# A decoder layer: part of self-attention's mask moved from TensorE to GpSimd, new orders of issue, one transfer for the maxima's rows

**Profiler page.** The page is one execution under the profiler, slowest core; times in us unless marked ns, Lnnn a source line. Parts: engine busy times, 40 slices in busy tenths (PEclk is TensorE's granted clock), DMA queues, the critical chain, the costliest instruction groups (busy, mean ns, idle before and its releaser), DMA issues. The chain is left out here.

```text
span 3469.0 us, 75242 instructions
## 1 busy us (share of the span) xinstructions
PE 3084.8 (89%) x22162; PEld 2127.0 (61%) x22354; DVE 2388.1 (69%) x5422; ACT 1726.1 (50%) x3331; POOL 755.9 (22%) x1022
## 2 busy tenths in 40 slices
PE   5999999999999999995888888888888399899998
PEld 3666666666666666663555666666665244588887
DVE  3666666666666666663777777777777588777776
ACT  2444444444444444442555555555555178644444
POOL 3211112111111121111222222222222044311111
PEclk9999999999999999996888777778888699999999
DMA  6667677676676776753666556566665178655554
GB/s 86 103 100 104 98 98 104 99 103 100 101 102 99 99 103 98 105 84 72 123 124 121 121 122 125 123 126 124 122 122 120 63 270 305 254 182 190 196 188 145
DMA packets 383696, 444.55 MB, mean 128 GB/s; under 512 B 93712, under 2 KB 309904, under 8 KB 383632
## 3 DMA queue, kind: packets, MB, share of 16 engines
q1 hardware_dynamic: 383632, 443.75, 62.3%
HBM read 146.81 MB, written 117.44 MB: 76 GB/s over the span
## 5 line engine op out<-in xcount | busy, mean ns | idle before, releaser
L430 ACT ACTIVATE probs<-bank 128x512 f32<-128x512 f32 (+2 forms) x896 | 509.9, 570 | 321.4 <-PE bank L337 314.9
L333 PE MATMUL bank<-mask,ident_b 128*128 128x512 bf16 (+2 forms) x1600 | 583.6, 368 | 67.5 <-DVE negmax L475 40.9
L475 DVE TENSOR_REDUCE negmax<-bank 128x2 f32<-128x512 f32 (+2 forms) x896 | 557.1, 645 | 59.0 <-PE bank L337 58.4
L1400 PE MATMUL bank_f<-w2q,hq 128*128 128x256 f32 x2048 | 444.0, 380 | 7.0 <-ACT hq L1415 7.0
L1400 PEld LDWEIGHTS bank_f<-w2q,hq 128*128 128x128 f32 x2048 | 390.3, 191 | 60.4 <-ACT hq L1415 7.1
L959 DVE TENSOR_REDUCE negmax<-bank 128x4 f32<-128x480 f32 x512 | 325.7, 648 | 129.7 <-PE bank L775 129.4
L905 ACT ACTIVATE probs<-bank 120x512 f32<-120x512 f32 x512 | 290.4, 593 | 246.7 <-PE bank L786 243.3
L786 PE MATMUL bank<-qst,kst 99*120 99x256 bf16 x1024 | 249.4, 346 | 109.0 <-DMA qst<-nmT 108.6
L337 PE MATMUL bank<-kst,qst 96*128 96x256 bf16 (+1 forms) x2048 | 333.0, 253 | 13.3 <-issue 9.9
L337 PE MATMUL bank<-qst,kst 99*128 99x256 bf16 (+1 forms) x2048 | 332.3, 253 | 3.9 <-issue 0.2
L333 PEld LDWEIGHTS bank<-mask,ident_b 128*128 128x128 bf16 x1792 | 172.7, 96 | 196.0 <-DVE negmax L475 95.6
(11 more groups left out here) (166 smaller groups left out, 5027.5 us busy)
## 6 DMA issues: line engine op xcount, KB each, us to landing
hidden_scratch<-hid SPq DMA_DIRECT2D x96, 512.0 KB, 2.7
back<-hidden_scratch SPq DMA_DIRECT2D x96, 512.0 KB, 5.2
qst<-part0q SPq DMA_DIRECT2D x192, 130.0 KB, 3.8
kst<-part0k SPq DMA_DIRECT2D x192, 130.0 KB, 4.5
qst<-part0q SPq DMA_DIRECT2D x192, 128.0 KB, 3.8
xT<-in_xT SPq DMA_DIRECT2D x64, 260.0 KB, 2.8
qst<-part1q SPq DMA_DIRECT2D x128, 130.0 KB, 5.0
kst<-part1k SPq DMA_DIRECT2D x128, 130.0 KB, 5.7
```

Of the source, the lines that this page charges most:

```text
L333: nc.tensor.matmul(bank[:, 0:nh * cols], ident_b[:], (mask0, mask1)[t][:, 0:nh, :], start=True, stop=False, skip_group_check=True)
L430: nc.scalar.activation(probs[u][:], e_bank[i % 2][:, 0:nh * cols], ACT.Exp, scale=float(dh) ** -0.5).then_inc(probs_ready, 1)
L475: nc.vector.tensor_reduce(negmax[:, t, h0:h0 + nh], s_bank[i % 2][:, 0:nh * cols].rearrange("p (h k) -> p h k", k=cols), AX.X, ALU.max, ne ...
L1400: last = nc.tensor.matmul(banks[2 + c.parity][:, t * d:(t + 1) * d], hq[j % 2][:, i, t * P:(t + 1) * P], w2q[:, 2 * j + i, :], start=(j + ...
```

**Old kernel.**

| | before |
|---|---|
| median of 3 runs | 3468.25 us |
| the profiled execution's own time | 3470.79 us |
| its span | 3469.0 us |
| TensorE busy (matmul) | 3084.8 us, 89% |
| VectorE busy | 2388.1 us, 69% |
| ScalarE busy | 1726.1 us, 50% |
| GpSimd busy | 755.9 us, 22% |
| mean granted TensorE clock | 0.919 |

**Task.**

```python
def _block_mask(seq_len):
    i = jnp.arange(seq_len)[:, None]
    j = jnp.arange(seq_len)[None, :]
    window = jnp.abs(i - j) <= 32                    # BLOCK_SIZE // 2
    glob = (i < 4) | (j < 4)                         # NUM_GLOBAL
    return window | glob
...
scores = jnp.einsum('bhsd,bhtd->bhst', q, k) * SCALE     # 16 heads of 16
scores = jnp.where(mask[None, None], scores, -jnp.inf)
attn = jax.nn.softmax(scores, axis=-1)
out = jnp.einsum('bhst,bhtd->bhsd', attn, v)
...
x = _layernorm(x + self_attention(x))
x = _layernorm(x + cross_attention(x, ctx_1024))     # the same without a mask, 120 keys
x = _layernorm(x + ffn(x))
```

**Patch.** Self-attention's second pass drops the mask matmul in ten of its fourteen units. GpSimd instead sets the masked probabilities to zero after the exponential, with two `affine_select` a unit, and the values' matmuls wait for these. The four other units keep the matmul, with a new mask tile. The tokens are no longer rolled by four rows (the residual's load and the store are one transfer each in the file's order; the second pass reads queries from column 0 and the second key tile from column 4 on). The orders of all engines are new in both attention layers, and so is the order of SyncE's transfers in cross-attention. The three transfers of the maxima's rows are one, in both layers. The feed-forward layer is as it was.

```diff
+HALF = 32
 E_ORDER = (0, 1, 8, 2, 9, 3, 4, 10, 5, 11, 6, 7, 12, 13)
 PV_AFTER = (5, 8, 10, 14)
+ON_POOL = (0, 1, 2, 3, 4, 5, 6, 8, 10, 11)
-SELF_PE = """s s q0 s e s e q1 s e k0 s e s e wo k1 s e s e s e pv s e s e pv s e s e e pv e nm v pv"""
-SELF_ACT = """q0 e e q1 e p2q k0 e e k1 e p2k e ln e e e e e e e nm"""
-SELF_DVE = """tb s s norm s t2 q0 s q1 s s k0 s k1 s y s s xo s s ta s s v"""
+SELF_PE = """s q0 s s q1 e s e s e k0 e s e s k1 s s e wo e e pv e s s e e pv s e s pv s e e v nm pv"""
+SELF_ACT = """q0 e e e q1 e e k0 p2q k1 e e e e p2k e e e ln e e nm"""
+SELF_DVE = """s tb s q0 s norm s s q1 s s t2 s s k0 y k1 s s ta s s s xo v"""
+SELF_POOL = """resid m m m m m p3q m m m p3k m m neg"""
...
-                    for p in range(3):
-                        sp.dma_start(qst[f.slot][srows + p:srows + p + 1, :, :],
-                                     nmT[p * heads:(p + 1) * heads, :]).then_inc(nm_loaded[f.slot], 16)
+                    sp.dma_start(qst[f.slot][srows:srows + 3, :, :],
+                                 nmT[:]).then_inc(nm_loaded[f.slot], 16)
...
+                    elif kind == "m" and attend is not None:
+                        b, e = attend, ON_POOL[i]
+                        t, h0, nh, cols = unit(E_ORDER[e])
+                        rows, token = ((P - 4, 132), (P, 4))[t]
+                        pr = probs[E_ORDER[e]][0:rows, :].rearrange("p (h c) -> p h c", c=cols)
+                        after, upto = token + HALF + 1, min(cols, token + rows - HALF - 1)
+                        lone_wait(pool, ready, n_const, (probs_ready, b.count(units, e + 1)))
+                        nc.gpsimd.affine_select(out=pr[:, :, after:cols], in_=pr[:, :, after:cols], compare_op=ALU.is_ge, fill=0.0,
+                                                base=token + HALF - after, pattern=[[0, nh], [-1, cols - after]],
+                                                channel_multiplier=1).then_inc(masked, 1)
+                        lone_wait(pool, ready, n_const, (masked, b.count(2 * len(ON_POOL), 2 * i + 1)))
+                        nc.gpsimd.affine_select(out=pr[:, :, 4:upto], in_=pr[:, :, 4:upto], compare_op=ALU.is_ge, fill=0.0,
+                                                base=4 + HALF - token, pattern=[[0, nh], [1, upto - 4]],
+                                                channel_multiplier=-1).then_inc(masked, 1)
...
             def scores_exp(b, e):
                 if e == 0:
-                    pe.wait_ge(nm_loaded[b.slot], (b.turn + 1) * 48)
+                    pe.wait_ge(nm_loaded[b.slot], (b.turn + 1) * 16)
                 wait(pe, probs_ready, b.count(units, e - 1))
-                scores(e_bank[e % 2], E_ORDER[e], False, srows + 3, kst[b.slot], qst[b.slot],
-                       lambda h: h % 8 * 2 + h // 8).then_inc(st_done, 1)
+                t, h0, nh, cols = unit(E_ORDER[e])
+                clear = e in ON_POOL
+                if not clear:
+                    nc.tensor.matmul(e_bank[e % 2][:, 0:nh * cols], ident_b[:], mask2[:, 0:nh, :], start=True, stop=False,
+                                     skip_group_check=True)
+                for i in range(nh):
+                    j = (h0 + i) % 8 * 2 + (h0 + i) // 8
+                    last = nc.tensor.matmul(e_bank[e % 2][:, i * cols:(i + 1) * cols], kst[b.slot][0:srows + 3, j, key0[t]:key0[t] + P],
+                                            qst[b.slot][0:srows + 3, j, 0:cols], start=clear, stop=True, skip_group_check=not clear)
+                last.then_inc(st_done, 1)
             def times_v(b, g):
...
-                pe.wait_ge(probs_ready, b.count(units, PV_AFTER[g]))
+                late = [e for e in range(PV_AFTER[g]) if e not in ON_POOL]
+                pe.wait_ge(masked, b.count(2 * len(ON_POOL), 2 * (PV_AFTER[g] - len(late))))
+                if late:
+                    pe.wait_ge(probs_ready, b.count(units, late[-1] + 1))
...
-CROSS_PE = """x s s e x2t e s q s e s e pv s wo e s e s v pv e e pv nm k pv"""
-CROSS_ACT = """k x e p2k x2t e q e p2q e e e ln e e nm xo"""
-CROSS_DVE = """k s tb s norm s t2 s q s s y s s bn v ta newton peak"""
-CROSS_POOL = """p3k resid p3q neg"""
+CROSS_PE = """s s x s x2t s e e s q e s e wo e s s e pv v e e pv pv nm pv k"""
+CROSS_ACT = """k x p2k x2t e e q e e p2q e e e e ln nm xo"""
+CROSS_DVE = """tb s s k s norm s t2 peak s q s y s s bn v ta newton"""
+CROSS_POOL = """p3k p3q neg resid"""
```

More of the change, by code:

```diff
@@ L117, in unit, with self_attention @@
     return 1, 3 * (u - 8), min(3, 16 - 3 * (u - 8)), 164
-def self_attention(nc, nb, d, heads, xT_in, xr_in, weights, x_out, ident_f, ident_b, mask0, mask1):
+def self_attention(nc, nb, d, heads, xT_in, x_in, weights, x_out, ident_f, ident_b, mask0, mask1, mask2):
     wqk, wv, wo, bqk, bv, bo = weights
@@ L125, in self_attention @@
     srows = NSLOT * dh
+    key0 = (132, 4)
     units = len(E_ORDER)
@@ L195, in self_attention @@
         probs_ready = sem("probs_ready")
+        masked = sem("masked")
         turned = sem("turned")
@@ L273, in _ @@
             pool.wait_ge(ready, n_const)
-            def third(b, i):
-                pool.wait_ge(p2_ready, b.count(2, i + 1))
-                nc.gpsimd.tensor_tensor(part[i][2][:], rest[i][:], part[i][1][:], ALU.subtract).then_inc(p3_ready, 1)
             def step(ahead, new, front, attend, end):
[L280 to L298, removed]
@@ new lines, in step @@
+                for kind, i in numbered(SELF_POOL):
+                    if kind == "resid" and attend is not None:
+                        b = attend
+                        pool.wait_ge(xb_loaded[b.slot], (b.turn + 1) * 16)
+                        nc.gpsimd.tensor_tensor(xb[b.slot][:], xb[b.slot][:],
+                                                b_o[:].unsqueeze(1).broadcast_to([P, qt, d]), ALU.add).then_inc(resid_ready, 1)
+                    elif kind in ("p3q", "p3k") and new is not None:
+                        f = ("p3q", "p3k").index(kind)
+                        pool.wait_ge(p2_ready, new.count(2, f + 1))
+                        nc.gpsimd.tensor_tensor(part[f][2][:], rest[f][:], part[f][1][:], ALU.subtract).then_inc(p3_ready, 1)
+                    elif kind == "m" and attend is not None:
[12 more added lines that the diff above has]
+                                                channel_multiplier=-1).then_inc(masked, 1)
+                    elif kind == "neg" and front is not None:
+                        b = front
+                        pool.wait_ge(s_read, b.count(units, units))
+                        wait(pool, nm_done, b.count(1, 0))
+                        nc.gpsimd.tensor_tensor(nm_parts[:, :, 0, :], negmax[:], ones, ALU.mult).then_inc(nm_step, 1)
+                        pool.wait_ge(nm_step, b.count(4, 1))
+                        nc.gpsimd.tensor_tensor(nm_rest[:], negmax[:], nm_parts[:, :, 0, :], ALU.subtract).then_inc(nm_step, 1)
+                        pool.wait_ge(nm_step, b.count(4, 2))
+                        nc.gpsimd.tensor_tensor(nm_parts[:, :, 1, :], nm_rest[:], ones, ALU.mult).then_inc(nm_step, 1)
+                        pool.wait_ge(nm_step, b.count(4, 3))
+                        nc.gpsimd.tensor_tensor(nm_parts[:, :, 2, :], nm_rest[:], nm_parts[:, :, 1, :], ALU.subtract).then_inc(nm_step, 1)
@@ L325, in project_v, with scores @@
                     for k in range(dk):
-                        last = nc.tensor.matmul(f_bank[0][:, t * d:(t + 1) * d], xT[b.slot][:, k, t * P:(t + 1) * P],
+                        last = nc.tensor.matmul(f_bank[0][:, t * d:(t + 1) * d], xT[b.slot][:, k, key0[t]:key0[t] + P],
                                                 w_v[:, k, :], start=(k == 0), stop=(k == dk - 1))
                 last.then_inc(v_done, 1)
-            def scores(bank, u, first, rows, still, moving, order):
+            def scores(bank, u, still, moving):
                 t, h0, nh, cols = unit(u)
@@ L335, in scores @@
                 for i in range(nh):
-                    j = order(h0 + i)
-                    last = nc.tensor.matmul(bank[:, i * cols:(i + 1) * cols], still[0:rows, j, t * P:(t + 1) * P],
-                                            moving[0:rows, j, wide - cols:wide], start=False, stop=True, skip_group_check=True)
+                    j = h0 + i
+                    last = nc.tensor.matmul(bank[:, i * cols:(i + 1) * cols], still[0:srows, j, t * P:(t + 1) * P],
+                                            moving[0:srows, j, wide - cols:wide], start=False, stop=True, skip_group_check=True)
                 return last
@@ L366, in times_v @@
                         _, h0, _, cols = unit(u)
-                        last = nc.tensor.matmul(o_bank[g // 2][32 * i:32 * i + dh + 1, (g % 2 + 1) * sq - cols:(g % 2 + 1) * sq],
+                        last = nc.tensor.matmul(o_bank[g // 2][32 * i:32 * i + dh + 1, g % 2 * sq:g % 2 * sq + cols],
                                                 v[b.slot][:, t, h, :], probs[u][:, (h - h0) * cols:(h - h0 + 1) * cols],
```

(32 more changed lines are left out.)

13 lines of the change are left out of this document (5 added, 8 removed).

**Estimate beforehand.** TensorE's matmul queue was taken to bound self-attention, while cross-attention was not at TensorE's limit. 3468 less 115 us (self-attention) and 45 us (cross-attention) gave 3308 us, predicted as 3310 us, range 3220 to 3410.

**Outcome.** New time over old: 0.9331, so faster.

The changed kernel takes 3235.95 us (3232.01 to 3239.66 over 4 runs) against 3468.27 us: ratio 0.9331, 95% interval 0.9315 to 0.9347, 232 us less. The profiled execution's own time is 3237.61 us and its span 3235.9 us.

The account below looks back on a forecast made before the run.

Parts of the forecast that it names:

- The matmul queue is the bound in self-attention: Self-attention: TensorE, busy 479.20 of 500 us at clock 1.00, limits the stage at 23.8 us a batch.
- Ten mask matmuls are 2.2 us a batch, and 1.8 us of it is kept: Self-attention: dropping ten mask matmuls saves at most 139 us over 64 batches; 115 us taken as kept.
- GpSimd has room, and most of the waiting hides behind three units: Self-attention: GpSimd needs 16 us of 21.6 a batch; values' matmuls, three units behind, mostly hide the wait for masks.
- the way in which the prediction said the kernel could get slower: Self-attention: late GpSimd masks, TensorE gaps, clock 0.81, over 2 us a batch more than masks give; near 3560 us; slower 0.09.
- In cross-attention the wait for the maxima's rows should go, and the gain is a shorter path: Cross-attention: one transfer and new order end the 1.7 us wait a batch; 0.7 us a batch gained, 45 us.
- if the clock rises as the gap goes, it is more: Cross-attention: a clock rising from 0.81 as the gap goes would gain more than 45 us; no size given.

**Why the prediction was right, and where it was not.**

The prediction was 3310 us with a range of 3220 to 3410 us, faster with a chance of 0.88. The measured 3236 us lies in the range, 74 us under the point and 16 us from its lower end. Both gains were put too low, 115 us for 145 in self-attention and 45 us for 88 in cross-attention. The direction in self-attention was understood; in cross-attention it came out by another way than said, and that this sum still landed in the range is in part luck.

**What caused the result.** In self-attention, 145 of the 232 us, it is masks and orders together: of 2.27 us a batch the new orders give 1.26 without GpSimd's masks, and the masks give 1.01 on top of them, but lose 1.5 without them. In cross-attention, 88 us, it is TensorE's clock: the granted clock rose from 0.81 to 0.89, and the same matmuls kept TensorE busy 12.8 us a batch in place of 14.3. The periods of self-attention, in us a batch (first and last entry: before and after the change):

| orders | ten masks on TensorE | ten masks on GpSimd |
|---|---|---|
| old | 24.02 | 25.52 |
| old, v ahead of the maxima's transposes | 24.30 | 22.89 |
| new | 22.76 | 21.75 |

Every entry but the first also has the change's unrolled tokens and its one transfer for the maxima's rows. What these two are worth by themselves was not run; together with the swap of v they gain nothing (24.30 us).

**"The matmul queue is the bound in self-attention": right.** With the new orders and all masks on TensorE it was busy 500.00 of 500 us. (The prediction's period of 23.8 us is 500 us over a rounded count of 21 batches; it is 24.02 us.)

**"Ten mask matmuls are 2.2 us a batch, and 1.8 us of it is kept": the term was mis-sized, and a second term was missing.** With the new orders the masks' move is worth 22.76 - 21.75 = 1.01 us. Putting ten matmuls of zeros back into the changed kernel cost 1.03 us. Most of the rest of 2.2 us appears as idle time: 0.96 us a batch, of which 0.70 us is the wait for k's last part to land in its stack. Making that part one unit earlier on GpSimd did not end this wait (0.8 us a batch, period 21.96 us, and the values' matmuls waited longer for masks), so what bounds that arrival stays open. The missing term is the orders: without GpSimd's masks they closed the old kernel's 1.0 us of idle time a batch and gave 1.26 us in all. The prediction gave them nothing in self-attention.

**"GpSimd has room, and most of the waiting hides behind three units": right with the new orders only.** The prediction put GpSimd at 16 us a batch with the gaps between its selects, which fits the period, and held that the values' matmuls, three units behind the masks, would hardly wait. GpSimd was busy 313 us in 500, 13.6 us a batch without such gaps, and the values' matmuls waited 1.5 us in 23 batches. But the late result that hurts is another: the maxima's parts, which GpSimd makes after its last mask. With the old orders TensorE stood 1.7 us a batch at their transposes, and self-attention's period rose from 24.02 to 25.52 us: the masks were a loss of 1.5 us a batch. (That kernel took 3474.4 us, ratio 1.0022, only because cross-attention had its new orders and gained about as much.) This is near the way in which the prediction said the kernel could get slower (late masks, gaps on TensorE, a lower clock), and the clock there did fall, to 0.96. One swap, v's projection (eight matmuls, about 2 us) put ahead of these transposes, brought the period to 22.89 us, 2.63 us less. Only 1.3 us of this is idle time (3.2 to 2.0 us a batch); the rest is busy time (22.3 to 20.9 us for the same matmuls), with the clock going from 0.96 to 1.00. So a part of what late masks cost in the old orders was the clock. Without the masks the same swap removed nothing (24.30 us against 24.02 before the change).

**"In cross-attention the wait for the maxima's rows should go, and the gain is a shorter path": the wait went, but the gain is not that.** The step that failed is that idle time would fall. The prediction expected 0.7 us a batch from a gap that closes. TensorE's idle time is 2.60 us a batch before (61.6 of 400 us at a period of 16.87) and 2.71 us after (70.0 of 400 at 15.50); the 1.8 us gap for the maxima became a 2.2 us gap for q's last part. What fell is its busy time, from 14.3 to 12.8 us a batch, for the same matmuls. Before the change:

```profile
1800.00:2200.00 400.00, 338.41 (x2586) 238.22 (x2585) 292.93 (x712) 218.04 (x496) 93.73 (x165) 0.81 0.60 122
```

Windows of one batch of before, which are the gap, what follows it, and later on:

```profile
2008.75:2010.50 1.75, 0.01 (x1) 0.00 (x0) 1.37 (x4) 0.74 (x2) 0.00 (x0) 0.95 0.05 9
2010.50:2017.00 6.50, 6.47 (x36) 4.91 (x36) 4.91 (x11) 3.49 (x8) 1.93 (x2) 0.50 0.62 192
2017.50:2022.50 5.00, 5.00 (x48) 3.54 (x45) 3.34 (x8) 1.51 (x3) 1.80 (x4) 1.00 1.04 143
```

and of one batch after the change:

```profile
2010.30:2012.50 2.20, 0.00 (x0) 0.00 (x0) 0.88 (x3) 1.58 (x4) 0.00 (x0) 1.00 0.99 203
2012.50:2015.50 3.00, 2.80 (x19) 2.49 (x20) 2.34 (x6) 0.90 (x2) 0.10 (x1) 0.50 0.75 222
2016.00:2025.00 9.00, 9.00 (x91) 6.56 (x88) 8.82 (x22) 6.96 (x15) 3.40 (x7) 1.00 0.65 100
```

The eighth entry, 0.50, is 1.2 GHz. After the gap TensorE works at half clock in both kernels: 6.8 us a batch before, 3.4 us after, and so in every batch between 1950 and 2090 us. Work that takes 6.8 us at half clock takes 3.4 us at full clock, so the shorter stretch is worth about 1.7 us a batch by this estimate; the busy time fell by 1.5 us. The Trainium skill, "TensorE: Matmul & The Clock Gate", section "HAM oscillation — how this bites in real kernels", describes a wait that comes back in every tile and lets the clock fall each time. This trace agrees that it comes back each time, with 0.81 and 0.89 as the stage's means, but the waits of the page's example are about 3 to 5 us long, and here 1.8 and 2.2 us were followed by half clock.

That the clock is a cause and no bystander is shown on the changed kernel: with five useless matmuls in the gap, 2.2 us of added work a batch, the clock was 1.00 and the period fell from 15.50 to 14.30 us, the whole kernel to 3170.2 us. TensorE was busy 376.75 of 400 us there, 13.5 us a batch; less the 2.2 us of filler that is 11.3 us for the kernel's own matmuls, against 12.8 us without filler. The prediction had this only as "if the clock rises as the gap goes, it is more", and the gap did not go. Why half clock lasts 6.8 us in one kernel and 3.4 us in the other, behind gaps of like length, no run shows; what in the change raised the clock therefore stays open.

Of the change's parts in cross-attention: the one transfer with the old orders gave 0.98 us of 1.37 (clock 0.92, with half clock in only some of the batches, but 3.1 us idle a batch); with the new orders three transfers were no slower than one (15.38 against 15.50 us), since nothing waits for the maxima any more; and SyncE's old order in the changed kernel cost 0.47 us. So the parts replace each other rather than add up. With four filler matmuls ahead of the second pass in the old orders the clock rose from 0.81 to 0.95 and the period did not fall (16.95 against 16.87 us): the wait moved ahead of the filler, which then stood in the path. So the clock's price in the kernel before stays open, and a higher clock alone is not a shorter period.

**What to carry to other kernels.**

Work moved to another engine is worth what the first engine's queue then really closes up; look at what the second engine makes last, who reads it, and put independent work there, as one swap decided here between 25.52 and 22.89 us a batch. Where a stage's granted clock is below 1.00, count idle time and busy time a batch separately: here, by the estimate above, the half-clock stretch behind the gap cost 3.4 us a batch before the change and 1.7 us after it, beside gaps of 1.8 and 2.2 us. A few filler matmuls in the gap are a cheap test of that price, if they are timed first and don't outlast the gap.

**What the runs showed of the hardware.**

In self-attention the changed kernel's longest wait on TensorE was 1.2 us, and 1.5 us with k's third part made earlier, and the granted clock stayed at 1.00; with a wait of 1.7 us in each batch (GpSimd's masks with the old orders) it was 0.96. In cross-attention gaps of 1.77 us before and 2.26 us after the change came back in every batch between 1950 and 2090 us, and each was followed by half clock.

A VectorE instruction that reads two SBUF tensors ran longer beside GpSimd's work. The normalization's multiply, which reads two SBUF tensors, took 422 ns a piece before the change and 681 ns in the mean after it. Two of its pairs in the changed kernel, the first beside nothing, the second beside GpSimd's residual addition:

```profile
610.95 0.76 DVE L520 TENSOR_TENSOR o_norm<-o_turn,rsum 128x256 f32<-128x256 f32 x2
611.88 1.27 POOL L284 TENSOR_TENSOR xb<-xb,b_o 128x512 f32<-128x512 f32 x1 [6.93 <-DMA xb<-in_x]
...
589.15 1.27 POOL L284 TENSOR_TENSOR xb<-xb,b_o 128x512 f32<-128x512 f32 x1 [6.14 <-DMA xb<-in_x]
589.44 1.74 DVE L520 TENSOR_TENSOR o_norm<-o_turn,rsum 128x256 f32<-128x256 f32 x2
590.38 0.53 POOL L298 TENSOR_SCALAR_AFFINE_SELECT probs<-probs 124x182 f32<-124x182 f32 x1
```

The pair takes 1.74 us in place of 0.76, and the select behind it 0.53 us in place of its usual 0.35. The reductions, which read PSUM, kept their times (678 and 680 ns in the mean). The Trainium skill, "SBUF — State Buffer", section "Who interferes with whom", says that a VectorE instruction with two SBUF inputs contends with a GpSimd instruction that reads SBUF; the trace agrees. What this costs the end was not tried; VectorE has slack in both stages.
